# A gather by row number shared between two DMA issuers: 62 indirect gathers for each image, 128 rows left to SyncE

## The edit

Image 0 of a pair gets 62 gathers as image 1 has, so SyncE fetches 128 rows for it too, 256 for a pair. The row numbers are loaded 16 at a time. In SyncE's list, the fetches of image 0 come first and those of image 1 behind them; the loads of text and patches, the stores and the moves stand at other places among them, and the move of a pair's last quarter stands in the turn of the pair after. VectorE also writes the list of row numbers for image 0 and waits for image 0's fetched rows in its last quarter (both follow from the count of gathers).

```diff
--- before.py
+++ after.py
@@ -52,10 +52,10 @@
 QUARTERS = 2 * KPT // QK
 HK = QK // 2
 LANES = 128
-GC = (63, 62)
+GC = (62, 62)
 GCOLS = max(GC)
 SINGLES = 128
-BATCH = 8
+BATCH = 16
 
 
 def gathers_of(k):
@@ -488,30 +488,40 @@
                 sp.dma_start(out[bass.ds(pair * 2 + j, 1), :, :].rearrange("a s d -> s (a d)"),
                              y[:, j, :]).then_inc(stored[j].sem, 16)
 
-            def serve(pair, ahead=None, first=False):
-
+            def fetches(pair, j, parts):
+                for part in parts:
+                    fetch(pair, j, part, 8)
+
+            def serve(pair, ahead=None, txt_of=None, first=False):
+
+                enlist(pair, 0)
+                fetches(pair, 0, (0, 1))
+                if txt_of is not None:
+                    load_txt(txt_of)
+                if not first:
+                    move(pair - 1, NQ - 1)
+                fetches(pair, 0, (2,))
                 if ahead is not None:
                     load_patches(ahead)
+                fetches(pair, 0, (3,))
                 move(pair, 0)
+                fetches(pair, 0, (4, 5))
+                move(pair, 1)
+                enlist(pair, 1)
+                fetches(pair, 0, (6, 7))
                 if not first:
                     store(pair - 1, 1)
-                move(pair, 1)
-                enlist(pair, 1)
-                for part in range(2):
-                    fetch(pair, 1, part, 8)
+                fetches(pair, 1, (0,))
                 move(pair, 2)
-                for part in range(2, 5):
-                    fetch(pair, 1, part, 8)
+                fetches(pair, 1, (1, 2))
                 move(pair, 3)
-                for part in range(5, 8):
-                    fetch(pair, 1, part, 8)
+                fetches(pair, 1, (3, 4))
                 move(pair, HQ)
+                fetches(pair, 1, (5, 6))
+                move(pair, HQ + 1)
+                fetches(pair, 1, (7,))
                 store(pair, 0)
-                move(pair, HQ + 1)
-                if ahead is not None:
-                    load_txt(ahead)
                 move(pair, HQ + 2)
-                move(pair, HQ + 3)
 
             sp.sem_inc(stored[0].sem, 16)
             sp.sem_inc(stored[1].sem, 16)
@@ -529,9 +539,11 @@
                 load_txt(pair)
             serve(0, 3, first=True)
             with sp.Fori(4, PAIRS) as ahead:
-                serve(ahead - 3, ahead)
-            for pair in range(PAIRS - 3, PAIRS):
+                serve(ahead - 3, ahead, ahead - 1)
+            serve(PAIRS - 3, txt_of=PAIRS - 1)
+            for pair in range(PAIRS - 2, PAIRS):
                 serve(pair)
+            move(PAIRS - 1, NQ - 1)
             store(PAIRS - 1, 1)
             for j in range(2):
                 sp.wait_ge(stored[j].sem, stored[j].at(PAIRS - 1, 16))
```

## The computation

```python
indices = jnp.take_along_axis(all_idx, best_pos, axis=-1)  # 8 heads x 8 rows a token
w_down = w_down_embed[indices]
w_up = w_up_embed[indices]
x = jnp.einsum('nd,nhkd->nhk', q_tok, w_down)
x = jax.nn.gelu(x)
vals = x * jax.nn.softmax(best_s, axis=-1)
out = jnp.einsum('nhk,nhkd->nd', vals, w_up)
```

## Baseline

| what | value |
|---|---|
| time, median of 3 runs | 2701.24 us (2701.1 to 2703.39) |
| the profiled execution | 2697.3 us, span 2695.5 us |
| POOL (GpSimd) busy | 1899.5 us (70%) |
| DVE (VectorE) busy | 1844.0 us (68%) |
| PE (TensorE) busy | 1702.2 us (63%) |
| ACT (ScalarE) busy | 1120.8 us (42%) |
| DMA engines, mean busy share in a slice | about 0.3 |
| chain that ended last | POOL 52%, issue 23%, DVE 10%, PE 6%, SPq 5% |
| single rows fetched by SyncE | 2016 recorded, 1.0 KB each |
| indirect gathers | 2000 |

### One profiled run, no edit

One profiled execution on the slowest core, in us unless ns is written; L12 is line 12 of the kernel. 1 busy time (PEld: TensorE's weight loads), 2 busy tenths in 40 slices (PEclk: granted clock), 3 DMA queues, 4 the chain that ended last, 5 costly groups with the idle time before them and its releaser, 6 DMA issues.

```text
span 2695.5 us, 51457 instructions
## 1 busy us (share of the span) xinstructions
PE 1702.2 (63%) x10784; PEld 1418.2 (53%) x10784; DVE 1844.0 (68%) x10643; ACT 1120.8 (42%) x3507; POOL 1899.5 (70%) x2004
## 2 busy tenths in 40 slices
PE   6848585665748667574876758585685758564312
PEld 4737464554646556464665647464574646453202
DVE  2567785868678675867867686786768678674622
ACT  1315344352534535354453535344362544444313
POOL 0037777777777777777777777777777777777775
PEclk9959697787869787786968778697867869777555
DMA  3013333433333343433334333333333333333332
GB/s 127 1 55 110 109 114 109 114 109 115 109 109 113 108 114 109 115 109 109 113 108 115 108 113 110 110 114 108 115 109 114 109 110 109 109 108 109 109 108 83
DMA packets 120946, 286.42 MB, mean 106 GB/s; under 512 B 41328, under 2 KB 53872, under 8 KB 120432
## 3 DMA queue, kind: packets, MB, share of 16 engines
q0 software_dynamic: 96000, 262.27, 33.8%
q1 hardware_dynamic: 24544, 21.47, 2.6%
q10 hardware_dynamic: 144, 0.39, 0.0%
HBM read 277.81 MB, written 2.06 MB: 104 GB/s over the span
## 4 chain that ended last, share of the span: by engine, by line
POOL 52%; issue 23%; DVE 10%; PE 6%; SPq 5%; DMA 1%; ACT 1%; POOLq 0%; DVEq 0%
POOL s_ring L424 52%; PE ps L543 5%; SPq L484 3%; DVE s_ring L1357 2%; SPq L478 1%; DVE s_h L1194 1%; DVE s_s L1224 1%; DVE s_i L1235 1%; PE ps L828 1%; SPq L456 1%; PE ps L548 0%; DMA s_moved_rows<-s_ring 0%; DVE s_bpos L1254 0%; DVE s_stats L1052 0%; DMA s_ring<-rows,s_idx 0%
## 5 line engine op out<-in xcount | busy, mean ns | idle before, releaser
L424 POOL DMA_INDIRECT s_ring<-rows,s_idx x2000 | 1899.3, 950 | 777.4 <-issue 771.3
L999 ACT ACTIVATE s_ring<-s_ring,s_val 126x128 f32<-126x128 f32 x2000 | 606.0, 401 | 188.2 <-DVE s_val L1380 187.5
L1357 DVE CUSTOM_DVE_ANT_0 s_ring<-s_ring,ps 126x128 f32<-126x128 f32 x2000 | 431.5, 281 | 365.9 <-DMA s_ring<-rows,s_idx 200.4
L828 PE MATMUL ps<-s_w_tok,s_ring 126*128 126x126 f32 x2000 | 345.8, 334 | 364.3 <-ACT s_ring L999 347.4
L828 PEld LDWEIGHTS ps<-s_w_tok,s_ring 126*128 126x128 f32 x2000 | 295.4, 177 | 393.4 <-ACT s_ring L999 356.9
L543 PE MATMUL ps<-s_w_moe,s_hidT 128*126 128x128 f32 x2048 | 295.6, 291 | 66.8 <-DVEq L1200 46.2
L543 PEld LDWEIGHTS ps<-s_w_moe,s_hidT 128*126 128x126 f32 x2048 | 276.9, 203 | 106.0 <-ACT s_hidT L953 59.9
L1194 DVE SCALAR_TENSOR_TENSOR s_h<-ps,s_wmoe,s_h 126x128 f32<-126x128 f32 x1024 | 287.4, 342 | 64.7 <-PE ps L543 37.7
L543 PE MATMUL ps<-s_hnTB,s_w_moe 128*128 128x252 f32 x1024 | 295.5, 415 | 0.0
L953 ACT ACTIVATE s_hidT<-ps 128x504 f32<-128x504 f32 x256 | 148.1, 584 | 258.4 <-PE ps L543 258.4
L990 ACT ACTIVATE s_gt<-s_gu 126x16 f32<-126x16 f32 x128 | 28.7, 225 | 435.3 <-DVE s_gu L1369 435.3
(11 more groups left out here) (152 smaller groups left out, 2379.2 us busy)
## 6 DMA issues: line engine op xcount, KB each, us to landing
s_single_rows<-rows SPq DMA_DIRECT2D x2016, 1.0 KB
s_ring<-rows,s_idx POOLq DMA_INDIRECT x2000
s_patches<-patches SPq DMA_DIRECT2D x16, 294.0 KB, 3.2
s_w_moe<-pack_moe SPq DMA_DIRECT2D x1, 4128.0 KB, 15.7
s_moved_rows<-s_ring SPq DMA_DIRECT2D x192, 16.0 KB
out<-s_y SPq DMA_DIRECT2D x32, 63.0 KB
s_h<-txt SPq DMA_DIRECT2D x16, 77.0 KB
s_w_pk<-pack_pk SPq DMA_DIRECT2D x1, 1222.5 KB, 18.8
```

Of the source, the lines that this page charges most:

```text
L424: pool.indirect_dma_start(ring[:, k % SLOTS, r, :], None, rows, bass.IndirectOffsetOnAxis(ap=idx[:, k // HQ, col:col + 1], axis=0),).then_ ...
L828: last = pe.matmul(ps[0:D, 7, j * S:(j + 1) * S], row_of(k, r)[:, D:2 * D], ident[0:S, 0:S], start=k % HQ == 0 and r == 0, stop=k % HQ == ...
L999: last = act.activation(row, row, ACT.Copy, scale=val[:, k % 2, r:r + 1])
L1357: dve.tensor_tensor_reduce(out=row, in0=row, in1=qcur[:, k // HQ, :], scale=1.0, scalar=0.0, op0=ALU.mult, op1=ALU.add, accum_out=xd[:, b, ...
```

## A guess before measuring

The prediction took GpSimd's issue of gathers to bound the kernel: 16 fewer at 1.25 us each save 20 us, start and tail unchanged, so 2701.2 - 20 = 2681 us, range 2676 to 2699.

## On the chip

Run time went down by 0.62%.

The changed kernel takes 2682.97 us, median of four runs (2682.28 to 2687.77), against 2701.17 us of before (2695.13 to 2703.39): 18.2 us less. The ratio is 0.9938 (95% interval 0.9924 to 0.9952).

A forecast was written before the change was run, and what follows sets the result against it.

The forecast's parts named there:

- GpSimd's gathers bound the kernel, and their count sets the time: GpSimd's issue path: 1.25 us a gather, 156.4 us per pair of 125; removing 16 gathers saves 20 us.
- SyncE would keep up: Condition on SyncE's queue: it finishes a pair's work in 155 us, so GpSimd's gathers still set the time.
- 146 to 154 us a pair: SyncE's work at most: 256 rows 125 to 133 us, moves some 12, two lists 7, stores and loads 2.
- 1.2 us with which a new run of rows starts behind a move: SyncE's queue: a new run of single rows starts about 1.2 us behind a move.
- 125 to 133 us for the rows: SyncE's 256 single rows, priced from 0.48 to 0.51 us a row, loads of row numbers inside.
- Less if longer register loads save anything: SyncE's row-number loads: the 256 rows take less than 125 to 133 us if fewer, longer loads save anything.
- The new order puts single rows into that time: SyncE's queue: single rows fill the 27.9 us it stood waiting to load text in the turn before.
- The strongest case on the other side: SyncE bounds at 160 us a pair: loading 16 costs as much a row, waits add 8 us; 2759 us; slower 0.13.
- Moves must only come in time for the ring of four slots: GpSimd's ring: moves come no later than it needs, with about 60 us between a slot's gathers and next use.
- left the start as it was: Before the first gather: 168.3 us of POOL's idle time, expected to stay as it is.
- about 22 us: The kernel's tail: about 22 us follow the last gather, expected to stay as they are.

The follow-up runs named there:

- the first experiments: Four: changed kernel without image 0 rows, with hardly any fetched, with loads of 8; kernel of before with one block of rows. Kernel of before beside them: 2700.11 us.

## Looking back

### Why the prediction was right

The main cause of the gain is the one named: GpSimd issues one gather less for each of 16 pairs, at 1.25 us each, on the path that sets the end. The forecast was 20 us less, 2681 us; measured were 18.2 us less, 2683 us.

- **GpSimd's gathers bound the kernel, and their count sets the time: shown.** With the new list and the larger register loads, but 125 gathers a pair, the kernel took 2701.0 us, ratio 1.0002 to the kernel of before. With 124 gathers and the rows in their place hardly fetched at all it took 2684.8 us, no less than the 2683.0 us of the full change.
- **SyncE would keep up: right, but the sum behind it was too low, and the larger register loads made up for it.** The forecast put SyncE's work at 146 to 154 us a pair at the price of loads of 8, against a turn of 155 us. With loads of 8 it measured 156 to 157 us, more than the 155.5 us that 124 gathers need. The forecast names 1.2 us with which a new run of rows starts behind a move, but its 125 to 133 us for the rows is hardly more than 256 times 0.48 to 0.51 us (123 to 131 us), and the new order has ten runs in a turn where the old one had three. With loads of 16 SyncE's work measures about 150.5 us of a turn of 155.6 us.
- **"Less if longer register loads save anything": the mis-weighed term.** The forecast treated this as a bonus; it is what keeps SyncE within the turn, so as a sum this part came out right by luck. A load of 8 numbers took 0.79 us and one of 16 1.23 us, about 5.6 us a pair between them, all of the spare time. With loads of 8 SyncE's queue became 55% of the chain and the kernel took 2697.3 us: 14.3 of the 18.2 us are held by this part of the change.
- **"The new order puts single rows into that time": right, and a condition.** The text load had cost SyncE 27.9 us of standing in a turn. With only that load put back at the end of the turn the kernel took 2840 us, since SyncE then stood 16.7 to 19.3 us in a turn with 5 us to spare. The strongest case on the other side, SyncE bounding the kernel at 160 us a pair and 2759 us, was thus near: one wait in another place gives more than that.
- **Moves must only come in time for the ring of four slots: too narrow.** With all 128 rows of image 0 in one block ahead of the first move the kernel took 3106 us, and 3099 us with the text load out of the way. The limit there was a loop that the forecast had not looked at. VectorE waits for image 0's last move; 60 to 64 us after it has that, SyncE gets the buffer that it waits for (of the text, or through TensorE of the patches); and SyncE issues the next such move only behind the block, so that VectorE goes on 120 to 124 us later, 184 us in all. In the change as made the text load was issued at 1428.44 and VectorE took up image 0's last quarter at 1514.44, 86 us later, so the same loop is about 146 us (an estimate: 60 + 86) and hides behind the 155.5 us of the gathers. VectorE waited 1.6 us for moves in the stretch from 1380 to 1570 us, against 38.1 us with the block.
- **The missing 1.8 us are within the scatter** (2682.3 to 2687.8 us against 2695.1 to 2703.4 us; the interval of the ratio allows 13 to 21 us). The forecast left the start as it was, but a wait of 3.1 us for TensorE in the first pair came with the change: it is in the profiles of both kernels that fetch image 0's rows for the first pair by loads of 16 in the new order, and with that order and no such rows the longest wait for TensorE is 0.3 us. The rest is not settled: the first gather started between 168.8 and 171.9 us, and POOL's pace was between 1.254 and 1.259 us a gather, in profiles of kernels in which it hardly waits. The forecast's "about 22 us" behind the last gather are 18.3 us from its end in both profiles; this drops out of the difference.

The Trainium skill (Trainium Kernel Development and Optimization, Key Constraints) says that transfers issued by the SP, ACT and POOL queues run on the same 16 DMA engines, and that issuing from several engines only saves issue time. The trace agrees: the DMA engines are about a third busy before and after, and what the change shifts is issue time, from GpSimd, whose turn was full, to SyncE, which had room.

### What to carry to other kernels

When work moves from a full issuer to a second one, add up the second one's whole turn, register loads and in-order waits included, and compare it with the period of the first: here 150.5 of 155.6 us paid off, 156 to 157 us gave most of it back. Then follow every wait in the fixed list: one on an engine that itself waits for a later entry of the same list closes a loop, whose length sets the period whatever the first issuer does, once it is the longer. Place such waits where their condition already holds, and keep short what stands between such a wait and the transfer that the other engine needs next: rows go ahead of the wait or behind that transfer, not in one block between them.

### What the runs showed of the hardware

- A load of 8 row numbers from SBUF into SyncE's registers took about 0.79 us and one of 16 about 1.23 us, as pieces of the chain (0.71 to 1.06 and 1.15 to 1.50 us). From the two, as an estimate, 0.055 us a number and 0.35 us for the load itself. The Trainium skill (Runtime: NRT & Kernel Launch, Instruction fetch mechanics) gives about 200 ns a register for loads from HBM; no run here loads registers from HBM.
- GpSimd's pace of indirect gathers, 1.25 us each, did not change measurably when SyncE's single-row transfers beside it rose from 128 to 256 a pair (2684.8 us without nearly all of the added ones, 2683.0 us with them).
- The gather pace differed by up to 0.4% between the profiles of four kernels in which GpSimd hardly waits (1.254 to 1.259 us), and 19 executions of the kernel of before beside the first experiments spread from 2694.4 to 2703.6 us, while the whole effect studied here is 0.6%; a gain of this size needs several runs on both sides.
